# Graph layer with weights by relation: sorting 20,000 edges by indirect scatters in place of permutation matmuls

### Which function is being tuned?

```python
N, D, R, E = 1250, 1024, 8, 20000        # nodes, width, relations, edges
def _rgcn(x, edge_index, edge_type, weight, root, bias):
    src, dst = (edge_index[0], edge_index[1])
    msgs = x[src]
    out = x @ root + bias
    for r in range(weight.shape[0]):
        mask = (edge_type == r).astype(x.dtype)
        sums = jax.ops.segment_sum(msgs * mask[:, None], dst, num_segments=n)
        cnt = jax.ops.segment_sum(mask, dst, num_segments=n)
        mean = sums / jnp.maximum(cnt, 1.0)[:, None]
        out = out + mean @ weight[r]
    return out
...
x = x + gnn(layernorm(x), ...)           # u = _rgcn(...), h = tanh(u) * z + x * (1 - z), z a gate of u and x
x = x + ffn(layernorm(x))                # input of 8 bits, ternary weights
```

### What was edited?

Each edge's pair (source node, relation and destination code) is written by an indirect scatter of GpSimd into row lane x 176 + column of a zeroed table of 22,528 rows of 8 bytes in DRAM: 160 scatters of 125 edges, 2 a tile in units 2 and 3, then 4 a tile in units 4 to 6. At the start of unit 7 GpSimd waits for all of them and loads the table into SBUF, where VectorE forms the indices from it in place of `perm_b`. The batches of units 4 to 7 keep the count matmuls alone. The lower weight parts that are formed during units 4 to 7 (those of units 5 to 8) move from GpSimd to VectorE, and VectorE forms the indices after the last of them.

```diff
+        tab_dram = nc.dram_tensor("tab_dram", [P * CH, 2], F32, kind="Internal").ap()
...
+        row_i = ei[0]
+        pairs_e = extra[0:EP, 3 * EC:5 * EC].rearrange("p (c o) -> p c o", o=2)
...
-        OHW = NB * (P + 2 * CH + CH + TP + NT * R)
+        tab_sb = big[:, 4608:4608 + 2 * CH].rearrange("p (c o) -> p c o", o=2)
+        OHW = NB * (TP + NT * R)
+        scatters = {(n, i, s, m): q for n, i, s, m, q in
+                    [(1, 0, s, m, range(2 * (s * NT + m), 2 * (s * NT + m) + 2)) for s in range(2) for m in range(NT)] +
+                    [(2, (g // NT) // 2, (g // NT) % 2, g % NT, range(40 + 4 * g, 44 + 4 * g)) for g in range(3 * NT)]}
...
# SyncE
+            sp.wait_ge(s_const, 4)
+            sp.dma_start(tab_dram.rearrange("(p c) o -> p (c o)", p=P),
+                         idx_all[:, :, :].rearrange("p a c -> p (a c)")[:, 0:2 * CH].bitcast(F32)).then_inc(tab_zero, 16)
...
# TensorE
-                    pe.matmul(perm_b[:, 0:2 * CH], ohl[:, c, :], rhs[:, c, :], start=False, stop=end, skip_group_check=True)
                     ins = pe.matmul(cnt_b[0:TP, 0:NT * R], ohlow[:, c, 0:TP], oh80[:, c, :], start=False, stop=end,
                                     skip_group_check=True)
...
# VectorE
+            dve.tensor_copy(pairs_e[:, :, 0], srcf)
+            done(dve.tensor_copy(pairs_e[:, :, 1], bfld))
...
+            done(dve.scalar_tensor_tensor(plf, plf, float(CH), pcf, ALU.mult, ALU.add))
+            dve.tensor_copy(row_i, plf).then_inc(pos_ready, 1)
...
-                    dve.tensor_tensor(eq, io(CH), bc(cols(pcf), CH), ALU.is_equal).then_inc(eq_ready, 1)
-                    dve.tensor_tensor(ohl, io(P), bc(cols(plf), P), ALU.is_equal)
-                    dve.tensor_tensor(ohlow, io(P), bc(cols(lowf), P), ALU.is_equal)
-                    dve.tensor_tensor(oh80, io(NT * R), bc(cols(k80), NT * R), ALU.is_equal)
-                    dve.wait_ge(eq_ready, b + 1)
-                    dve.tensor_tensor(rhs[:, :, 0:CH], eq, bc(cols(srcf), CH), ALU.mult)
-                    dve.tensor_tensor(rhs[:, :, CH:2 * CH], eq, bc(cols(bfld), CH), ALU.mult).then_inc(oh_ready, 1)
...
+                            dve.tensor_tensor(ohlow, io(P), bc(cols(lowf), P), ALU.is_equal)
+                            dve.tensor_tensor(oh80, io(NT * R), bc(cols(k80), NT * R), ALU.is_equal).then_inc(oh_ready, 1)
+                        if 1 <= m <= KT:
+                            g = (i * units2 + (first2 + s)) * KT + (KT + m)
+                            dve.wait_ge(w_hi_done, g)
+                            dve.wait_ge(w_lo_done, g - 1)
+                            dve.tensor_tensor(w_lo[:, (s + 1) % 2, m - 1, :], w_stage[:, (m - 1) % STG, :],
+                                              f(w_hi[:, (s + 1) % 2, m - 1, :]), ALU.subtract).then_inc(w_lo_done, 1)
...
+            dve.wait_ge(tab_in, 16)
+            done(dve.tensor_scalar(ti, tab_sb[:, :, 1], -1.0, None, ALU.add))
...
# GpSimd, in every tile m of a unit
+                        for c in scatters.get((n, i, s, m), ()):
+                            if c == 0:
+                                pool.wait_ge(pos_ready, 1)
+                                pool.wait_ge(tab_zero, 16)
+                            pool.indirect_dma_start(out=tab_dram, in_=pairs_e[:, c, :], in_offset=None,
+                                                    out_offset=bass.IndirectOffsetOnAxis(ap=row_i[:, c:c + 1], axis=0)
+                                                    ).then_inc(s_scat, 16)
+                        if (n, i, s, m) == (2, 1, 1, 0):
+                            pool.wait_ge(s_scat, 16 * EC)
+                            pool.dma_start(tab_sb, tab_dram.rearrange("(p c) o -> p c o", p=P)).then_inc(tab_in, 16)
-                        if 1 <= m <= KT and n < 3:
+                        if 1 <= m <= KT and n < 2:
                             pool.wait_ge(w_lo_done, u * KT + (KT + m - 1))
                             w_split_lo(u * KT + (KT + m), (s + 1) % 2, m - 1)
```

More of the change, by code:

```diff
@@ L156, in build @@
         idx_ready = sem("idx_ready")
+        tab_zero = sem("tab_zero")
+        pos_ready = sem("pos_ready")
+        s_scat = sem("s_scat")
+        tab_in = sem("tab_in")
         s_inv = sem("s_inv")
@@ L215, in build @@
         w_all = idx_all[:, 1, :].bitcast(F32)
-        OHW = NB * (P + 2 * CH + CH + TP + NT * R)
+        tab_sb = big[:, 4608:4608 + 2 * CH].rearrange("p (c o) -> p c o", o=2)
[3 more added lines that the diff above has]
+                    [(2, (g // NT) // 2, (g // NT) % 2, g % NT, range(40 + 4 * g, 44 + 4 * g)) for g in range(3 * NT)]}
         def batch_slot(s):
             at, res = s * OHW, []
-            for w in (P, 2 * CH, CH, TP, NT * R):
+            for w in (TP, NT * R):
                 res.append(big16[:, at:at + NB * w].rearrange("p (c w) -> p c w", c=NB))
@@ L490, in sort_batch @@
             def sort_batch(b, s):
-                ohl, rhs, _, ohlow, oh80 = batches[s]
+                ohlow, oh80 = batches[s]
                 pe.wait_ge(oh_ready, b + 1)
@@ L556, in _ @@
                                 z = idx_all[:, :, :].rearrange("p a c -> p (a c)").bitcast(F16)
-                                pe.matmul(perm_b[:, 0:2 * CH], z[:, 0:P], z[:, 0:2 * CH], start=True, stop=True)
                                 pe.matmul(cnt_b[0:TP, 0:NT * R], z[:, 0:TP], z[:, 0:NT * R], start=True, stop=True)
@@ L948, in io @@
                 return iota[0:EP, 0:w].unsqueeze(1).to_broadcast([EP, NB, w])
[L950 to L955, removed]
-                    dve.tensor_tensor(eq, io(CH), bc(cols(pcf), CH), ALU.is_equal).then_inc(eq_ready, 1)
-                    dve.tensor_tensor(ohl, io(P), bc(cols(plf), P), ALU.is_equal)
-                    dve.tensor_tensor(ohlow, io(P), bc(cols(lowf), P), ALU.is_equal)
-                    dve.tensor_tensor(oh80, io(NT * R), bc(cols(k80), NT * R), ALU.is_equal)
-                    dve.wait_ge(eq_ready, b + 1)
-                    dve.tensor_tensor(rhs[:, :, 0:CH], eq, bc(cols(srcf), CH), ALU.mult)
-                    dve.tensor_tensor(rhs[:, :, CH:2 * CH], eq, bc(cols(bfld), CH), ALU.mult).then_inc(oh_ready, 1)
+            first2, iters2, units2 = LOOPS[2][0:3]
+            with dve.Fori(0, iters2) as i:
+                for s in range(units2):
+                    for m in range(NT):
+                        if sorts(2, s, m):
+                            b20 = s * NT + m
+                            b = i * (EC // NB // 2) + b20
+                            ohlow, oh80 = batches[b20 % 2]
+                            cols = lambda ap: ap[:, bass.ds(b * NB, NB)]
+                            dve.wait_ge(oh_used, b + 1)
+                            dve.tensor_tensor(ohlow, io(P), bc(cols(lowf), P), ALU.is_equal)
[6 more added lines that the diff above has]
+                                              f(w_hi[:, (s + 1) % 2, m - 1, :]), ALU.subtract).then_inc(w_lo_done, 1)
             dve.wait_ge(oh_used, EC // NB + 2)
@@ L973, in _ @@
             dve.reciprocal(tabs[0:TP, :], tabs[0:TP, :]).then_inc(idx_ready, 1)
-            done(dve.tensor_scalar(ti, perm_b[:, CH:2 * CH], -1.0, None, ALU.add))
+            dve.wait_ge(tab_in, 16)
+            done(dve.tensor_scalar(ti, tab_sb[:, :, 1], -1.0, None, ALU.add))
             done(dve.tensor_scalar(tj, ti, P - 1, None, ALU.bitwise_and))
@@ L980, in _ @@
             done(dve.tensor_scalar(sv[:, 0, :], sv[:, 0, :], 0.0, None, ALU.max))
-            done(dve.scalar_tensor_tensor(idx_all[:, 0, 0:CH], sv[:, 0, :], float(N), perm_b[:, 0:CH], ALU.mult, ALU.add))
+            done(dve.scalar_tensor_tensor(idx_all[:, 0, 0:CH], sv[:, 0, :], float(N), tab_sb[:, :, 0], ALU.mult, ALU.add))
             done(dve.scalar_tensor_tensor(sv[:, 1, :], low, float(NT * R), sv[:, 0, :], ALU.mult, ALU.add))
             done(dve.tensor_tensor(idx_all[:, 1, 0:CH], sv[:, 1, :], low_s[:, 0:CH], ALU.add))
-            dve.scalar_tensor_tensor(low_s[:, 0:CH], perm_b[:, CH:2 * CH], 0.0, low, ALU.is_equal, ALU.add).then_inc(idx_ready, 1)
+            dve.scalar_tensor_tensor(low_s[:, 0:CH], tab_sb[:, :, 1], 0.0, low, ALU.is_equal, ALU.add).then_inc(idx_ready, 1)
             def split(c, at, half):
@@ L1291, in _ @@
                         gather_pair(p, half)
-                if n == 3:
+                if n in (1, 2, 3):
                     for i in range(iters):
```

### What did one profiled run look like?

One profiled execution on the slowest core, in us unless ns is written; L12 is line 12 of the kernel. 1 busy time (PEld: TensorE's weight loads), 2 busy tenths in 40 slices (PEclk: granted clock), 3 DMA queues, 4 the chain that ended last, 5 costly groups with the idle time before them and its releaser, 6 DMA issues.

```text
span 1561.3 us, 21842 instructions
## 1 busy us (share of the span) xinstructions
PE 1502.3 (96%) x6780; PEld 1181.7 (76%) x6780; DVE 991.2 (63%) x1776; ACT 559.4 (36%) x907; POOL 754.8 (48%) x677
## 2 busy tenths in 40 slices
PE   6999999999999999999999999999979999978978
PEld 5877877777777778787787877878757878757854
DVE  6466904984885365555345556538868888556886
ACT  3311222111111233433233433325534555436652
POOL 3223312222322577777547777626646656066630
PEclk9999999999999999999999999999999999988989
DMA  6343532222212555555545655657786777653313
GB/s 219 108 154 105 171 115 91 82 67 72 82 65 80 155 168 177 162 181 159 157 139 162 177 162 164 173 178 239 227 207 166 220 229 225 193 177 122 116 64 132
DMA packets 106102, 235.78 MB, mean 151 GB/s; under 512 B 20525, under 2 KB 22180, under 8 KB 105994
## 3 DMA queue, kind: packets, MB, share of 16 engines
q0 software_dynamic: 38368, 107.06, 25.0%
q1 hardware_dynamic: 67626, 127.41, 23.9%
HBM read 173.32 MB, written 63.64 MB: 152 GB/s over the span
## 4 chain that ended last, share of the span: by engine, by line
PE 85%; DVE 4%; DMA 4%; issue 3%; POOL 2%; ACT 1%; DVEq 0%; SPq 0%; POOLq 0%; ACTq 0%
PE yb L505 23%; PE yb L507 22%; PE yb L506 22%; PE ab L486 3%; PE ab L487 2%; PE perm_b L496 2%; PE yb L619 1%; DMA w_stage<-in_weights 1%; PE cnt_b L486 1%; PE perm_b L486 1%; PE cnt_b L487 1%; PE perm_b L487 1%; PE ab L619 1%; DMA gath<-y_dram,idx_all 1%; DMA agg<-in_ffn_weight 1%
## 5 line engine op out<-in xcount | busy, mean ns | idle before, releaser
L505 PE MATMUL yb<-w_hi,xt_hi 128*128 128x512 f32 (+1 forms) x1680 | 668.7, 398 | 2.2 <-DVE xt_lo L333 2.2
L507 PE MATMUL yb<-w_hi,xt_lo 128*128 128x512 f32 (+1 forms) x1680 | 663.2, 395 | 0.0
L506 PE MATMUL yb<-w_lo,xt_hi 128*128 128x512 f32 (+1 forms) x1680 | 662.3, 394 | 0.0
L505 PEld LDWEIGHTS yb<-w_hi,xt_hi 128*128 128x128 f32 (+1 forms) x1680 | 313.3, 186 | 78.2 <-DVE xt_lo L333 3.4
L507 PEld LDWEIGHTS yb<-w_hi,xt_lo 128*128 128x128 f32 (+1 forms) x1680 | 312.7, 186 | 77.6
L506 PEld LDWEIGHTS yb<-w_lo,xt_hi 128*128 128x128 f32 (+1 forms) x1680 | 313.2, 186 | 75.2
L649 ACT ACTIVATE evict<-yb 128x512 f32<-128x512 f32 (+1 forms) x190 | 113.2, 596 | 691.0 <-PE yb L507 691.0
L1233 POOL DMA_INDIRECT gath<-y_dram,idx_all x264 | 263.5, 998 | 146.2 <-DVE msg_lo L993 65.7
L1197 POOL TENSOR_TENSOR w_lo<-w_stage,w_hi 128x512 fp32r<-128x512 f32 x64 | 106.8, 1668 | 322.4 <-ACT w_hi L633 308.2
L1230 POOL DMA_INDIRECT w_slot<-inv_dram,idx_all x176 | 177.0, 1006 | 92.5 <-issue 40.5
L993 DVE SCALAR_TENSOR_TENSOR msg_lo<-gath,w_slot,msg_hi 128x512 fp32r<-128x512 f32 x132 | 99.2, 751 | 142.1 <-ACT msg_hi L701 141.1
(11 more groups left out here) (245 smaller groups left out, 1590.2 us busy)
## 6 DMA issues: line engine op xcount, KB each, us to landing
w_stage<-in_weights SPq DMA_DIRECT2D x174, 256.0 KB, 3.6
y_dram<-evict SPq DMA_DIRECT2D x144, 256.0 KB
agg<-in_ffn_weight POOLq DMA_DIRECT2D x16, 512.0 KB, 4.4
rz_dram<-evict SPq DMA_DIRECT2D x27, 256.0 KB
agg<-in_x SPq DMA_DIRECT2D x9, 512.0 KB, 5.0
agg<-rz_dram SPq DMA_DIRECT2D x9, 512.0 KB, 3.4
gath<-y_dram,idx_all POOLq DMA_INDIRECT x264, 3.9
gath<-in_x SPq DMA_DIRECT2D x8, 512.0 KB, 5.1
```

The source lines that it names most:

```text
L505: pe.matmul(o, xh, w_hi[:, s, k, :], start=k == 0, stop=False)
L506: pe.matmul(o, xh, w_lo[:, s, k, :], start=False, stop=False)
L507: return pe.matmul(o, xl, w_hi[:, s, k, :], start=False, stop=k == KT - 1)
```

### How long did it take before?

| | |
|---|---|
| time, median of 3 runs | 1562.66 us (1561.8 to 1564.09) |
| profiled execution | 1563.04 us, its span 1561.3 us |
| TensorE matmul busy | 1502.3 us (96%) |
| VectorE busy | 991.2 us (63%) |
| ScalarE busy | 559.4 us (36%) |
| GpSimd busy | 754.8 us (48%) |
| chain that ended last | TensorE 85%, VectorE 4%, DMA 4%, GpSimd 2%; `perm_b` L496 2% |
| granted TensorE clock | 0.986 of full speed |

### What did the forecast say?

TensorE was taken to bound the kernel in units 4 to 7; 32 batches losing 0.65 to 0.78 us each give 21 to 25 us, taken as 22.5: 1562.7 - 22.5 = 1540 us, range 1535 to 1548.

### Did it help?

New time over old: 0.9865, so faster.

The changed kernel takes 1540.49 us (median of 4 runs, 1539.31 to 1542.86) against 1562.23 us (median of 4) for the kernel before: a ratio of 0.9865, 95% interval 0.9849 to 0.9881. The profiled executions have spans of 1537.6 and 1561.3 us, both at a mean granted clock of 0.986.

A forecast was written before the change was run, and what follows sets the result against it.

The forecast's parts named there:

- The mechanism: In units 4 to 7, TensorE's time is that of its instructions; removing every pair's permutation matmul shortens it.
- the sum: Over 32 batches in units 4 to 7, TensorE loses 21 to 25 us, taken as 22.5 us.
- The upper bound for what a count matmul keeps: TensorE batches: 0.055 us, from eight short 16-bit matmuls with loads in 0.44 us; a batch keeps 0.28 us.
- the lower bound: TensorE batches: the count matmul starts its successor after 0.03 us; a batch keeps 0.15 us.
- The price of a scatter: On GpSimd, a scatter costs what an indirect gather does, 1.08 us; 120 need some 150 us of 230.
- Two scatters a tile: Units 2 and 3: two per tile fit into GpSimd's 4.26 us of idle time ahead of a lower weight part.
- the 4 us that the forecast gave it: VectorE's index work after the last lower part (about 506 us): four microseconds, which should cost nothing.
- this last wait: Gathers wait for the stored y until 519.19, almost 12 us after the table of inverses was sent.
- The feared case: 20,000 writes of 8 bytes drain slowly: over 2.2 us a scatter delays unit 7; at 3 us, 1640 us; slower: 0.05.
- VectorE's relief: VectorE loses three large masks and both products per batch, gains 32 subtractions of about 0.7 us: less work.

### Why was the prediction right, and where steps of it missed?

The forecast was 1540 us, 22.5 us under the kernel before, from the removal of 160 matmuls on the engine that sets the time. It came out at 1540.5. The mechanism held. That the two agree to 0.5 us is in part luck: the sum was 1.5 us short of what the trace shows, and the medians moved by 2 us less than the spans.

- **The main cause is TensorE's own instruction time.** The 160 permutation matmuls of 352 columns stood in a stretch in which TensorE had no gap. With 160 matmuls of the same shape put back alone, the changed kernel takes 1564.7 us, ratio 1.0012 (0.9997 to 1.0027) to the kernel before. With the permutation matmuls alone taken out of the kernel before, no scatters and no moved lower parts, and its gathers given made-up distinct rows, since the order of the edges is then left out, it takes 1540.0 us. Both directions close.
- **The size.** The forecast put a batch's loss at 0.65 to 0.78 us and took 22.5 us for 32. Measured: 0.93 us became 0.18, 0.75 us each and 24.0 us in all; the medians moved by 21.7 and the profiled spans by 23.7. The upper bound for what a count matmul keeps, 55 ns, was that of a transpose of 128 columns; one of 80 columns with its load takes 36 ns, near the lower bound. The Trainium skill, page "TensorE: Matmul & The Clock Gate", section "Weight-path perf modes — Fast Weight Load (FWL) and DoubleRow", says that a load of 128 weights of a type other than fp32 is sped up by being split into four chunks that go in parallel. The trace agrees as far as it goes: the records show loads of 96 to 105 ns, yet the matmuls that need them start 36 ns apart.
- **The price of a scatter, the step that missed.** The forecast took 1.08 us, the duration of a gather, and had 120 scatters done in some 150 us, long before unit 7. A scatter takes 1.19 us and 0.30 us pass before the next; the first of units 4 to 6 began at 261 us and the last ended at 454 us, 21 us into unit 7, 193 us for 120. The sum did not close either: 120 x 1.08 is 130 us, and 150 us are 1.25 us a scatter. That is the distance at which gathers start in the kernel before, idle time included; only the first two are 1.39 us apart:

```profile
520.58 0.96 POOL L1233 DMA_INDIRECT gath<-y_dram,idx_all  x1 [0.30 <-issue]
521.85 0.95 POOL L1230 DMA_INDIRECT w_slot<-inv_dram,idx_all  x1 [0.30 <-issue]
523.10 0.95 POOL L1233 DMA_INDIRECT gath<-y_dram,idx_all  x1 [0.30 <-issue]
```

- **Two scatters a tile did not fit everywhere.** The forecast fitted them into 4.26 us of idle time, read in unit 1. In unit 2 GpSimd also sends off a ternary weight, and its tile with two scatters took 6.1 us against 5.6 before. TensorE did not wait for it.
- **Why this cost nothing.** The index work could not begin until VectorE had formed the last lower weight part, at 481 us, 27 us after the last scatter. It took the 4 us that the forecast gave it and ended at 485 us, and the gathers waited to 494 us for the store of y anyway. The forecast had named this last wait (almost 12 us of slack), and it stood at 11.2 us.
- **Where the price would have counted.** With the lower weight parts of units 5 to 8 left on GpSimd beside the scatters, most tiles take GpSimd 7.1 to 7.6 us against 5.7 on TensorE; TensorE then waits 39.4 us in nine waits and the kernel takes 1587.1 us. By the forecast's price the two would have fitted (4 x 1.08 + 1.3 = 5.6 us). Even at the 1.25 us from gather to gather they would not have (6.3 us). In units 4 to 7 of the kernel before TensorE waited for nothing, so the move to VectorE had nothing to gain there; it is what keeps the scatters off the path.
- **The feared case, slowly draining writes of 8 bytes, did not happen.** From issue to landing a scatter took 2.6 us in the median (8.4 at most), and GpSimd waited 1.7 us for the last. The figures of this case in the forecast do not close: with 230 us for 120 scatters the limit is 1.9 us each and not 2.2, and 360 us in place of 230 would end near 1670 us and not 1640. The measured 1.49 us from scatter to scatter is under either limit.
- **VectorE's relief** (125 us less work) is worth nothing here: the kernel that kept all its masks, left the permutation matmuls out and gathered distinct rows has a span of 1537.7 us, the changed kernel 1537.6.

### What carries over to other kernels?

When one engine is busy without a gap, the gain of removing an instruction is the distance between starts that it causes, not its recorded duration: these matmuls have records of 0.31 us and were worth 0.15 us each here. Work moved to an idle engine is free only while that engine's cycle per tile, gaps between instructions included, stays under the bound engine's cycle; compare the two tile by tile and move other work away first, as was done here. An experiment that leaves out the data behind an index changes the access pattern as well: give it other spread indices (with all lanes on one row, the kernel without the permutation matmuls took 1585.1 us in place of 1540.0).

### What did the runs show of the hardware that was not expected?

- Gathers of y whose 128 lanes all read one row landed after 5.4 us, against 3.8 us for distinct rows, in two kernels that differ in the indices and in the one small instruction that makes them; the kernel time was 1585.1 against 1540.0 us. Over the 385 us from 491 us on both kernels ran the same number of TensorE matmuls to one (1668 and 1669); the loss came later, where from 1100 to 1360 us the DMA engines were busy 0.93 of the time (0.71 in the changed kernel). Why one row is slower was not tried.
- A scatter that ran beside VectorE's work on the ternary weights took 2.27 us in place of 1.19, and VectorE's subtraction-compare, which ran beside the end of the scatter and the lower weight part behind it, 2.74 us. In the kernel before it took 2.20 us beside a lower weight part and 1.28 us with GpSimd idle. Timeline of VectorE before, then of both engines after:

```profile
145.54 1.28 DVE L929 SCALAR_TENSOR_TENSOR gath<-agg,asum 128x1024 bf16<-128x1024 f32 x1
...
163.42 2.20 DVE L929 SCALAR_TENSOR_TENSOR gath<-agg,asum 128x1024 bf16<-128x1024 f32 x1
```

```profile
160.41 2.26 POOL L1278 DMA_INDIRECT tab_dram<-extra  x1 [0.31 <-issue]
...
161.56 0.75 DVE L944 TENSOR_SCALAR agg<-agg,asum 128x1024 f32<-128x1024 f32 x1
162.35 2.74 DVE L945 SCALAR_TENSOR_TENSOR gath<-agg,asum 128x1024 bf16<-128x1024 f32 x1
162.69 1.31 POOL L1219 TENSOR_TENSOR w_lo<-w_stage,w_hi 128x512 fp32r<-128x512 f32 x1
```

  The Trainium skill, page "GPSIMD Engine Reference", section "8. Key points", says that GpSimd shares its SBUF interfaces with VectorE and that the two contend for them in some forms of VectorE's instructions. These rows fit that, both sides being slower in the same stretch; no run here separated the two. TensorE did not wait for either engine there.
